# Attention: spread q and k splits, v rounded and split from its bank, rounded exponentials copied from the whole ones

## The chip, the core and the metric

The kernel runs on one core of a Trainium2 chip. The metric is the device time of one launch in microseconds (us), as the median of the runs. Engines are TensorE (PE in the profile; its weight loads are PEld), VectorE (DVE), ScalarE (ACT), GpSimd (POOL) and the queue SyncE (SP). Each takes its instructions in the order in which they were written, and waits on semaphores that others raise.

## The reference

A small language model: four layers of a convolutional token mixer, then multi-head causal attention whose keys and values come from a latent of rank 128, then a routed feed-forward part. Only attention is touched by the change. Of the reference, for B = 2 sequences of T = 2048 tokens, 16 heads of 64:

```python
k, v = (kv[..., :HD], kv[..., HD:])
q = (x @ w_q).reshape(Bx, Tx, N_HEAD, HEAD_SIZE)
att = jnp.einsum('bqhd,bkhd->bhqk', q, k) * scale
att = jnp.where(causal, att, -jnp.inf)
att = jax.nn.softmax(att, axis=-1)
y = jnp.einsum('bhqk,bkhd->bqhd', att, v)
```

Inputs and output are float32. TensorE's faster format (fp32r) keeps fewer bits, so the kernel splits most factors in a rounded part ("hi") and what is left ("lo") and multiplies hi by hi, hi by lo and lo by hi.

## The kernel before

Attention runs from about 950 to 2950 us of the span, in 33 **jobs**. A job attends one head of one sequence and at the same time prepares the next head; the first prepares only, the last attends only. The 8 pairs of heads give rounds of four jobs, hh = 0 to 3: seven rounds run as a loop, the last is written out behind it. In even jobs (hh = 0, 2) the next head is the second of its pair and the values of the next pair are projected. In odd jobs (hh = 1, 3) q and k of the next pair are projected.

A job has 40 **steps**, one for each tile of 128 keys by 512 queries under the causal mask: 4, 8, 12 and 16 steps for the four blocks of 512 queries. The last four tiles of each block lie on the diagonal and are 512, 384, 256 and 128 queries wide. At step s, TensorE makes the scores of the tile four steps ahead (LAG = 4; two matmuls, L1339 and L1340) into one of only two banks `ps_s`, then what the list `weave` adds, then the three matmuls that take tile s times the values into `ps_o` (L1351, L1352, L1354). ScalarE takes the exponential of the scores into `e` (L1233). For 16 tiles of a job, ACT_ROUNDS (4, 5, 7, 12, 14, 15, 17, 18, 24, 25, 27, 28, 30, 31, 33, 34), it takes it a second time from the same bank into the rounded `e_hi` (L1237), and POOL subtracts them into `e_lo` (L1138). For the other 24, POOL masks (L1151, diagonal tiles) and rounds (L1155), and VectorE subtracts (L1318). `scores_free` tells TensorE when a bank may be written again: after the second exponential on ACT_ROUNDS, else after the first.

`weave` puts the preparation of the next head on steps, the same list for every engine:

- "proj" (odd jobs, steps 0, 1, 3, 4, 6, 7, 9, 10): TensorE projects 512 columns of q or k into the one bank `ps_m` (L1382, L1385), ScalarE copies them out (L1209, L1211).
- "split" (steps 0, 2, 4, 6 of even and 2, 5, 8, 11 of odd jobs): for one block of 512 columns ScalarE writes the rounded q (L1223), the rounded k (L1224) and its copy on the other half of the partitions (L1225), VectorE writes the two low parts (L1281, L1284), and POOL a second copy of rounded q (L1168). ScalarE, VectorE and SP's transfer of the maxima wait there for the last value matmul of the job before (`pv_done`).
- "v" (even jobs, steps 13, 15, 17, 19): TensorE projects into `ps_m` (L1395), ScalarE copies to `v_raw` (L1216); one step later, "v_split", POOL rounds `v_raw` to `v_hi` (L1177) and VectorE subtracts to `v_lo` (L1289). TensorE may write `ps_m` again once ScalarE has copied it.
- "max" (40 units spread over the steps): TensorE makes scores of the next head without its low parts into a ring of three banks (L1412), VectorE reduces each to a row maximum (L1303, or L1299 with the mask). The first of a block waits for the low q and the second copy of k of that block.

## Time and profile before

| | |
|---|---|
| median of 3 runs | 3430.87 us (3425.61 to 3432.89) |
| the profiled execution | 3431.96 us, its span 3430.2 us |
| busy share of the span | PE 88%, DVE 75%, POOL 63%, ACT 56% |
| one round of four jobs (1488.0 to 1735.2 us) | 247.2 us |

The timeline views give for each instruction its start and duration on one engine and, in brackets, how long the engine sat idle before it and who ended that. Matmul rows overlap: a matmul of 512 columns is shown as 0.39 us, while the next can start 0.23 us later. So TensorE's idle time as listed is somewhat less than what it lost. ScalarE's rows overlap as well: 0.60 us each, while the next starts 0.48 us later.

### The profile page before, as it was taken

What the parts mean: (1) busy time and instruction counts of PE and PEld (TensorE: products, weight loads), DVE (VectorE), ACT (ScalarE), POOL (GpSimd) and SP (SyncE); (2) the same over time, 40 slices, a digit from 0 to 9 for tenths busy, and PEclk for the clock granted to TensorE, in tenths of its full rate; (3) what the DMA queues carried; (4) which work ended last, traced back from release to release, by engine and by line L of the source; (5) the groups of instructions that cost most, each with busy time, mean ns of one, the idle gap of its engine ahead of it and who ended that gap; (6) DMA issues with size and microseconds to landing.
All of it is one profiled execution on the core that took longest, in us unless ns stands there. A gap on an engine that the chain in (4) does not pass through costs nothing. (4 is left out here: it accounts for less than half of the span.)

```text
span 3430.2 us, 57717 instructions
## 1 busy us (share of the span) xinstructions
PE 3026.6 (88%) x13750; PEld 2186.3 (64%) x13750; DVE 2580.7 (75%) x4834; ACT 1922.4 (56%) x3650; POOL 2145.3 (63%) x2647
## 2 busy tenths in 40 slices
PE   6999999999679989989999989989999999688297
PEld 4677677776446666666666666666666666466186
DVE  6888888887577777777778778778778778465654
ACT  4555555555346666666667666666666666300164
POOL 4565657555437777777777777777778778400154
PEclk9999999999889999999999999999999999799599
DMA  4000100000100000000000000000000000342144
GB/s 136 7 13 1 31 1 25 1 1 13 63 6 12 13 10 10 15 8 14 11 10 14 10 11 14 9 12 12 11 12 12 9 11 9 108 143 104 61 123 90
DMA packets 138666, 100.70 MB, mean 29 GB/s; under 512 B 83936, under 2 KB 115936, under 8 KB 138080
## 3 DMA queue, kind: packets, MB, share of 16 engines
q1 hardware_dynamic: 120160, 74.78, 8.1%
q0 software_dynamic: 7680, 12.72, 1.9%
q10 hardware_dynamic: 10496, 9.51, 0.8%
q14 instruction: 209, 1.71, 0.4%
q8 instruction: 121, 1.98, 0.3%
HBM read 62.76 MB, written 34.21 MB: 28 GB/s over the span
## 5 line engine op out<-in xcount | busy, mean ns | idle before, releaser
L1233 ACT ACTIVATE at_e<-at_ps_s 128x512 f32<-128x512 f32 (+3 forms) x1280 | 675.4, 531 | 495.3 <-PE at_ps_s L1340 454.1
L1138 POOL TENSOR_TENSOR at_e_lo<-at_e,at_e_hi 128x512 fp32r<-128x512 f32 x512 | 699.6, 1374 | 205.5 <-ACT at_e_hi L1237 144.0
L1318 DVE TENSOR_TENSOR at_e_lo<-at_e,at_e_hi 128x512 fp32r<-128x512 f32 (+3 forms) x768 | 519.2, 676 | 117.1 <-POOL at_e_hi L1155 114.6
L1303 DVE TENSOR_REDUCE at_part_max<-at_ps_max 128x1 f32<-128x512 f32 x768 | 516.6, 684 | 100.6 <-PE at_ps_max L1412 93.3
L1412 PE MATMUL at_ps_max<-at_k_hh,at_q_hl 128*128 128x512 f32 (+3 forms) x1280 | 501.4, 409 | 81.9 <-DVE at_part_max L1303 51.6
L1155 POOL TENSOR_SCALAR at_e_hi<-at_e 128x512 fp32r<-128x512 f32 (+3 forms) x768 | 481.6, 627 | 135.4 <-POOL at_e L1151 97.7
L1339 PE MATMUL at_ps_s<-at_q_hl,at_k_hh 128*128 128x512 f32 (+3 forms) x1280 | 480.3, 375 | 45.5 <-ACT at_e_hi L1237 22.1
L1354 PE MATMUL at_ps_o<-at_e_lo,at_v_hi 128*66 128x512 f32 (+3 forms) x1280 | 468.6, 366 | 22.3 <-POOL at_e_lo L1138 14.5
L1351 PE MATMUL at_ps_o<-at_e_hi,at_v_lo 128*66 128x512 f32 (+3 forms) x1280 | 476.0, 372 | 0.5 <-POOL at_e_hi L1155 0.5
L1340 PE MATMUL at_ps_s<-at_q_hm,at_k_lo 128*128 128x512 f32 (+3 forms) x1280 | 471.4, 368 | 0.0
L1352 PE MATMUL at_ps_o<-at_e_hi,at_v_hi 128*66 128x512 f32 (+3 forms) x1280 | 464.1, 363 | 0.0
L470 DVE SCALAR_TENSOR_TENSOR tm_u<-tm_xin,tm_conv_w,tm_u 128x512 f32<-128x512 f32 x384 | 392.3, 1041 | 62.1 <-ACT tm_xin L350 53.0
L1412 PEld LDWEIGHTS at_ps_max<-at_k_hh,at_q_hl 128*128 128x128 f32 x1280 | 243.5, 192 | 183.9 <-DVE at_part_max L1303 75.7
L1339 PEld LDWEIGHTS at_ps_s<-at_q_hl,at_k_hh 128*128 128x128 f32 x1280 | 244.1, 191 | 155.2 <-ACT at_e_hi L1237 36.8
L1299 DVE CUSTOM_DVE_ANT_0 at_ps_max<-at_ps_max,at_mask_qk 128x128 f32<-128x128 f32 (+3 forms) x512 | 251.8, 494 | 72.3 <-PE at_ps_max L1412 64.5
L1237 ACT ACTIVATE at_e_hi<-at_ps_s 128x512 fp32r<-128x512 f32 x512 | 304.4, 594 | 0.0
L1340 PEld LDWEIGHTS at_ps_s<-at_q_hm,at_k_lo 128*128 128x128 f32 x1280 | 244.3, 191 | 39.2
L1354 PEld LDWEIGHTS at_ps_o<-at_e_lo,at_v_hi 128*66 128x66 f32 x1280 | 176.4, 138 | 127.2 <-DVE at_e_lo L1318 18.5
L324 POOL TENSOR_TENSOR tm_u<-tm_u,tm_gate 128x512 f32<-128x512 f32 x128 | 174.0, 1392 | 129.0 <-DVE tm_u L536 129.0
L1352 PEld LDWEIGHTS at_ps_o<-at_e_hi,at_v_hi 128*66 128x66 f32 x1280 | 176.7, 138 | 93.8 <-issue 10.9
L1151 POOL TENSOR_SCALAR_AFFINE_SELECT at_e<-at_e 128x128 f32<-128x128 f32 x512 | 185.3, 362 | 81.1 <-ACT at_e L1233 35.8
L621 PE MATMUL tm_ring_a<-tm_x_hi,tm_w_in_hi 128*128 128x512 f32 x512 | 219.4, 428 | 11.5 <-issue 6.7
(241 smaller groups left out, 5778.2 us busy)
## 6 DMA issues: line engine op xcount, KB each, us to landing
attention_t<-at_o_sb SPq DMA_DIRECT2D x128, 128.0 KB
ro_o_slab<-attention_t SPq DMA_DIRECT2D x8, 2048.0 KB, 11.0
ex_w_up<-in_w_up SPq DMA_DIRECT2D x8, 768.0 KB, 4.1
ex_w_dn<-in_w_dn SPq DMA_DIRECT2D x8, 768.0 KB, 5.9
tm_done<-in_w_in SPq DMA_DIRECT2D x8, 512.0 KB, 4.9
h_mixed<-tm_done SPq DMA_DIRECT2D x8, 512.0 KB, 2.8
la_rows<-h_mixed SPq DMA_DIRECT2D x8, 512.0 KB, 4.6
ro_rows<-h_mixed SPq DMA_DIRECT2D x8, 512.0 KB, 5.2
```

The source lines that it names most:

```text
L470: dve.scalar_tensor_tensor(out=acc, in0=xin[:, c, j:j + BLK], scalar=conv_w[:, l, c, j:j + 1], in1=acc, op0=ALU.mult, op1=ALU.add).then_in ...
L1138: pool.tensor_tensor(e_lo[sn % E_RING][:, off:], e[sn % E_RING][:, off:], e_hi[sn % E_RING][:, off:].bitcast(F32), ALU.subtract).then_inc( ...
L1155: pool.tensor_scalar(e_hi[sn % E_RING][:, off:], e[sn % E_RING][:, off:], 1.0, 1.0, ALU.mult, ALU.mult).then_inc(e_rounded_pool.sem, 1)
L1233: act.activation(e[sn % E_RING][:, off:], ps_s[sn % S_RING][:, off:], ACT.Exp, scale=SCALE).then_inc(e_ready.sem, 1)
L1303: dve.tensor_reduce(part_max[:, i, u:u + 1], ps_max[n % MAX_RING][:, 0:w], AX.X, ALU.max).then_inc(max_read.sem, 1)
L1318: dve.tensor_tensor(e_lo[sn % E_RING][:, off:], e[sn % E_RING][:, off:], e_hi[sn % E_RING][:, off:].bitcast(F32), ALU.subtract).then_inc(e ...
L1339: pe.matmul(out[:, off:], k_hh[h][:, keys], q_hl[h][:, queries], start=True, stop=False)
L1340: pe.matmul(out[:, off:], k_lo[h][:, keys], q_hm[h][:, queries], start=False, stop=True).then_inc(s_full.sem, 1)
L1351: pe.matmul(out[:, off:], v_lo[b][:, kc, h, :], e_hi[i][:, off:], start=(kc == 0), stop=False)
L1352: pe.matmul(out[:, off:], v_hi[b][:, kc, h, :], e_hi[i][:, off:], start=False, stop=False)
L1354: pe.matmul(out[:, off:], v_hi[b][:, kc, h, :], e_lo[i][:, off:], start=False, stop=(s in ENDS)).then_inc(pv_done.sem, 1)
L1412: pe.matmul(ps_max[n % MAX_RING][:, 0:w], q_hl[hn][:, i * P:(i + 1) * P], k_hh[hn][:, u * QB:u * QB + w], start=True, stop=True).then_inc( ...
```

## The change

- ACT_ROUNDS: `e_hi` is no longer a second exponential of the score bank but a copy of `e`, for which ScalarE waits until `e` is written. TensorE waits only for the exponential before it writes a bank again; `scores_free` is gone.
- The split of a block is spread over three steps, "q_round", then "k_round" and "q_low", then "k_low" and "q_copy". The blocks begin at steps 0, 2, 7, 12 of even jobs and 2, 5, 9, 13 of odd jobs. The max units start one step later.
- The wait for the last value matmul of the job before becomes one for its last scores (`s_full`).
- `v_raw` is gone: ScalarE writes `v_hi` straight from `ps_m`, VectorE subtracts reading `ps_m`, and TensorE writes `ps_m` again once that is done.

```diff
-            first, after = 3 if hh % 2 == 1 else 1, NP + NP // 2
+            after = NP + NP // 2
+            begun = (2, 5, 9, 13) if hh % 2 == 1 else (0, 2, 7, 12)
             for c in range(NQB):
-                at[first - 1 + (3 if hh % 2 == 1 else 2) * c].append(("split", c, c))
+                at[begun[c]].append(("q_round", c, c))
+                at[begun[c] + 1] += [("k_round", c, c), ("q_low", c, c)]
+                at[begun[c] + 2] += [("k_low", c, c), ("q_copy", c, c)]
...
-            last = NS - 2
+            first, last = begun[0] + 2, NS - 2
             for n, (i, u) in enumerate(UNITS):
-                s = max(first + n * (last - first) // NU, first + 3 * (i // KPQ))
+                s = max(first + n * (last - first) // NU, begun[i // KPQ] + 2)
...
-                sp.wait_ge(pv_done.sem, pv_done.done(g - 1))
+                sp.wait_ge(s_full.sem, s_full.done(g - 1))
...
-                            act.wait_ge(v_split.sem, v_split.done(jv, c - 1))
+                            act.wait_ge(pv_done.sem, pv_done.done(g - 1))
                             act.wait_ge(v_full.sem, v_full.done(jv, c + 1))
-                            act.activation(v_raw[c % 2][:], ps_m[:].rearrange("p (t h n) -> p t h n", t=KPQ, h=2),
-                                           ACT.Copy).then_inc(v_drained.sem, 1)
+                            act.activation(v_hi[bv][:, c * KPQ:(c + 1) * KPQ, :, 0:HD],
+                                           ps_m[:].rearrange("p (t h n) -> p t h n", t=KPQ, h=2),
+                                           ACT.Copy).then_inc(v_rounded.sem, 1)
...
-                            act.activation(e_hi[sn % E_RING][:, off:], ps_s[sn % S_RING][:, off:], ACT.Exp,
-                                           scale=SCALE).then_inc(e_rounded_act.sem, 1)
+                            act.wait_ge(e_ready.sem, e_ready.done(g + on, sn + 1))
+                            act.activation(e_hi[sn % E_RING][:, off:], e[sn % E_RING][:, off:],
+                                           ACT.Copy).then_inc(e_rounded_act.sem, 1)
...
-                pe.wait_ge(*scores_free(g, s - S_RING))
+                pe.wait_ge(e_ready.sem, e_ready.done(g, s - S_RING + 1))
...
-                            pe.wait_ge(v_drained.sem, v_drained.done(jv, c))
+                            pe.wait_ge(v_split.sem, v_split.done(jv, c))
```

Three places where the order on an engine changes. ScalarE, steps 0 and 1 of an even job (hh = 0), before:

```order
L1223 ACTIVATE at_q_hl1<-at_q_raw 64x512
L1224 ACTIVATE at_k_hh1<-at_k_raw 64x512
L1225 ACTIVATE at_k_hh1<-at_k_raw 64x512
L1230 ISA
L1232 REGISTER_ALU
L1233 ACTIVATE at_e4<-at_ps_s0 128x512
L1236 REGISTER_ALU
L1237 ACTIVATE at_e_hi4<-at_ps_s0 128x512
```

and after:

```order
L1211 ACTIVATE at_q_hl1<-at_q_raw 64x512
L1221 ISA
L1223 REGISTER_ALU
L1224 ACTIVATE at_e4<-at_ps_s0 128x512
L1227 REGISTER_ALU
L1229 ACTIVATE at_e_hi4<-at_e4 128x512
L1214 REGISTER_ALU
L1215 ACTIVATE at_k_hh1<-at_k_raw 64x512
L1216 ACTIVATE at_k_hh1<-at_k_raw 64x512
```

The two writes of k now stand behind the exponential and the rounded copy of tile 4.

POOL, the first steps of hh = 0, before, straight behind the branch of the loop:

```order
L1168 TENSOR_SCALAR at_q_hm1<-at_q_hl1 64x512
L1134 ISA
L1135 REGISTER_ALU
L1136 REGISTER_ALU
L1138 TENSOR_TENSOR at_e_lo4<-at_e4,at_e_hi4 128x512
L1134 REGISTER_ALU
L1135 REGISTER_ALU
L1136 REGISTER_ALU
L1138 TENSOR_TENSOR at_e_lo0<-at_e0,at_e_hi0 128x512
```

and after:

```order
L1132 TENSOR_TENSOR at_e_lo4<-at_e4,at_e_hi4 128x512
L1128 REGISTER_ALU
L1129 REGISTER_ALU
L1130 REGISTER_ALU
L1132 TENSOR_TENSOR at_e_lo0<-at_e0,at_e_hi0 128x512
L1139 REGISTER_ALU
L1141 REGISTER_ALU
L1149 TENSOR_SCALAR at_e_hi1<-at_e1 128x512
L1156 ISA
L1160 ISA
L1162 TENSOR_SCALAR at_q_hm1<-at_q_hl1 64x512
```

The copy of q now stands behind the low parts of tiles 4 and 5 and the rounding of tile 6.

VectorE, steps 13 and 14 of an even job, before:

```order
L1318 TENSOR_TENSOR at_e_lo1<-at_e1,at_e_hi1 128x512
L1288 ISA
L1289 TENSOR_TENSOR at_v_lo1<-at_v_raw0,at_v_hi1 128x8x64
L1295 REGISTER_ALU
L1303 TENSOR_REDUCE at_part_max<-at_ps_max0 128x1
```

and after:

```order
L1273 TENSOR_TENSOR at_q_hl1<-at_q_raw,at_q_hl1 64x512
L1289 REGISTER_ALU
L1297 TENSOR_REDUCE at_part_max<-at_ps_max1 128x1
L1311 REGISTER_ALU
L1312 TENSOR_TENSOR at_e_lo1<-at_e1,at_e_hi1 128x512
L1278 TENSOR_TENSOR at_k_lo1<-at_k_raw,at_k_hh1 64x512
L1282 ISA
L1283 TENSOR_TENSOR at_v_lo1<-at_ps_m,at_v_hi1 128x8x64
```

The low parts of q and k of the last block now stand around the low part of tile 16, ahead of the first low part of v.

## Rows read from the trace of the kernel before

**Rows 1.** The page, busy time of each engine.
```profile
PE 3026.6 (88%) x13750; PEld 2186.3 (64%) x13750; DVE 2580.7 (75%) x4834; ACT 1922.4 (56%) x3650; POOL 2145.3 (63%) x2647
```
**Rows 2.** Stretches: length, busy us by engine, granted clock, DMA; four jobs, hh 0 to 3.
```profile
core 0: us, PE busy (x) PEld busy (x) DVE busy (x) ACT busy (x) POOL busy (x), PEclk, DMA share, GB/s
1488.00:1554.60 66.60, 57.72 (x280) 42.10 (x279) 50.41 (x98) 39.97 (x79) 49.01 (x66) 0.95 0.07 10
1554.60:1613.90 59.30, 57.80 (x261) 39.47 (x259) 44.86 (x92) 40.65 (x78) 43.35 (x58) 1.00 0.07 12
1613.90:1674.70 60.80, 55.07 (x276) 40.37 (x274) 51.45 (x97) 39.03 (x77) 48.60 (x65) 0.97 0.08 14
1674.70:1735.20 60.50, 59.00 (x265) 40.27 (x264) 45.61 (x93) 41.33 (x80) 44.73 (x60) 1.00 0.07 10
```
**Rows 3.** Waits over attention: who for whom, us, times, longest.
```profile
ACT at_e L1233 <- PE at_ps_s L1340: 454.1, 670, 12.1
```
**Rows 4.** Timeline of TensorE, job hh = 2: start, us, instruction, idle before.
```profile
1617.24 0.53 PE L1412 MATMUL at_ps_max<-at_k_hh,at_q_hl 128*128 128x128 f32 x2 [1.39 <-DVE at_q_hl L1281]
...
1620.92 0.50 PE L1339 MATMUL at_ps_s<-at_q_hl,at_k_hh 128*128 128x512 f32 x1 [0.54 <-ACT at_e L1233]
...
1624.67 0.39 PE L1339 MATMUL at_ps_s<-at_q_hl,at_k_hh 128*128 128x256 f32 x1 [0.99 <-ACT at_e L1233]
...
1627.28 0.58 PE L1412 MATMUL at_ps_max<-at_k_hh,at_q_hl 128*128 128x256 f32 x1 [1.02 <-DVE at_part_max L1303]
...
1654.79 0.49 PE L1412 MATMUL at_ps_max<-at_k_hh,at_q_hl 128*128 128x512 f32 x1 [1.47 <-DVE at_part_max L1303]
```
**Rows 5.** Timeline of ScalarE, start of the same job.
```profile
1614.23 0.58 ACT L1244 ACTIVATE at_o_sb<-at_ps_o 66x512 f32<-66x512 f32 x1
1614.84 0.63 ACT L1223 ACTIVATE at_q_hl<-at_q_raw 64x512 fp32r<-64x512 f32 x1
...
1616.01 0.63 ACT L1225 ACTIVATE at_k_hh<-at_k_raw 64x512 fp32r<-64x512 f32 x1
1616.54 0.57 ACT L1233 ACTIVATE at_e<-at_ps_s 128x512 f32<-128x512 f32 x1
1617.02 0.58 ACT L1237 ACTIVATE at_e_hi<-at_ps_s 128x512 fp32r<-128x512 f32 x1
```
**Rows 6.** One line of the program, durations in ns (min/median/max).
```profile
L356 ACT ACTIVATE tm_w_in_hi<-tm_done x16: 612/624/629, 8.3 to 275.5; 128x512 fp32r<-128x512 f32 x16
...
L1289 DVE TENSOR_TENSOR at_v_lo<-at_v_raw,at_v_hi x64: 683/767/1779, 977.0 to 2765.8; 128x512 fp32r<-128x512 f32 x64
...
L1299 DVE CUSTOM_DVE_ANT_0 at_ps_max<-at_ps_max,at_mask_qk x512: 281/508/700, 961.3 to 2905.4; 128x128 f32<-128x128 f32 x43, 128x512 f32<-128x512 f32 x43, 128x384 f32<-128x384 f32 x43, 128x256 f32<-128x256 f32 x42
```
**Rows 7.** Timeline of POOL, end of one round and start of hh = 0.
```profile
1490.66 0.30 POOL L1155 TENSOR_SCALAR at_e_hi<-at_e 128x128 fp32r<-128x128 f32 x1 [0.20 <-POOL at_e L1151]
1496.57 0.61 POOL L1168 TENSOR_SCALAR at_q_hm<-at_q_hl 64x512 fp32r<-64x512 f32 x1 [5.62 <-issue]
1497.69 2.51 POOL L1138 TENSOR_TENSOR at_e_lo<-at_e,at_e_hi 128x512 fp32r<-128x512 f32 x2 [0.50 <-POOL at_q_hm L1168]
```
**Rows 8.** Timeline of TensorE in that job, hh = 0.
```profile
1499.00 0.45 PE L1354 MATMUL at_ps_o<-at_e_lo,at_v_hi 128*66 128x512 f32 x1 [2.42 <-POOL at_e_lo L1138]
...
1505.07 0.58 PE L1412 MATMUL at_ps_max<-at_k_hh,at_q_hl 128*128 128x256 f32 x1 [2.89 <-DVE at_part_max L1303]
```
**Rows 9.** Timeline of VectorE, jobs hh = 0 and hh = 2.
```profile
1502.56 1.73 DVE L1284 TENSOR_TENSOR at_k_lo<-at_k_raw,at_k_hh 64x512 fp32r<-64x512 f32 x1
...
1652.37 1.76 DVE L1289 TENSOR_TENSOR at_v_lo<-at_v_raw,at_v_hi 128x512 fp32r<-128x512 f32 x1
```
**Rows 10.** Timeline of POOL at the end of the second of these.
```profile
1650.66 2.93 POOL L1138 TENSOR_TENSOR at_e_lo<-at_e,at_e_hi 128x512 fp32r<-128x512 f32 x2
```
**Rows 11.** Timeline of TensorE in an odd job, hh = 3.
```profile
1680.86 0.50 PE L1339 MATMUL at_ps_s<-at_q_hl,at_k_hh 128*128 128x512 f32 x1 [0.32 <-ACT at_e_hi L1237]
...
1701.96 0.50 PE L1339 MATMUL at_ps_s<-at_q_hl,at_k_hh 128*128 128x512 f32 x1 [1.15 <-ACT at_e_hi L1237]
```

More of the change, by code:

```diff
@@ L914, in build_attention @@
         k_raw = sb("at_k_raw", [P, T])
-        v_raw = [sb(f"at_v_raw{i}", [P, KPQ, 2, HD]) for i in range(2)]
         q_hl = [sb(f"at_q_hl{h}", [P, T], F32R) for h in range(2)]
@@ L947, in build_attention @@
         v_full = steps("at_v_full", NQB)
-        v_drained = steps("at_v_drained", NQB)
         v_rounded = steps("at_v_rounded", NQB)
@@ L995, in rounded @@
             return e_rounded_pool.sem, e_rounded_pool.done(g, s + 1 - so_far(s, ACT_ROUNDS))
-        def scores_free(g, s):
-            if s % NS in ACT_ROUNDS:
-                return rounded(g, s)
-            return e_ready.sem, e_ready.done(g, s + 1)
         def projects_values(hh, rnd, runs):
@@ L1114, in _ @@
         def _(pool):
-            start(pool, [q_hi2, e_masked, e_rounded_pool, e_split_pool, v_rounded])
+            start(pool, [q_hi2, e_masked, e_rounded_pool, e_split_pool])
             pool.memset(mask_qk[:], 0.0).then_inc(zeroed, 1)
@@ L1157, in job @@
                     for what, n, c in todo[s]:
-                        if what == "split":
+                        if what == "q_copy":
                             cs = slice(c * QB, (c + 1) * QB)
@@ L1276, in job @@
                     for what, n, c in todo[s]:
-                        if what == "split":
+                        if what == "q_low":
                             cs = slice(c * QB, (c + 1) * QB)
-                            dve.wait_ge(pv_done.sem, pv_done.done(g - 1))
+                            dve.wait_ge(s_full.sem, s_full.done(g - 1))
                             dve.wait_ge(q_hi.sem, q_hi.done(g + 1, c + 1))
@@ L1282, in job @@
                                               ALU.subtract).then_inc(los.sem, 1)
+                        elif what == "k_low":
+                            cs = slice(c * QB, (c + 1) * QB)
                             dve.wait_ge(k_hi.sem, k_hi.done(g + 1, c + 1))
```

23 lines of the change are left out of this document (9 added, 14 removed).

## The prediction

> **What bounds the kernel now.** I read the page's busy shares first: TensorE is busy 88% of the span, the next engine 75% [rows 1]. Then the stretches, to see whether that holds job by job. Odd jobs take 59.3 and 60.5 us and keep TensorE busy for 57.8 and 59.0. Even jobs take 66.6 and 60.8 us with only 57.7 and 55.1 busy, at a mean granted clock of 0.95 and 0.97 against 1.00 [rows 2]. So TensorE's stream is the bound, and what can be won lies in stalls of the even jobs. ScalarE waits 454 us for scores [rows 3], but only because it is early: what counts is where TensorE waits for another engine. In the job hh = 2 those are 1.39 us (first max unit), 0.54 and 0.99 (scores of tiles 8 and 10, whose bank ScalarE has not read), 1.02 (a max unit at step 7) and 1.47 (one at step 23) [rows 4]. In hh = 0 a wait of 2.42 us for POOL's low part of tile 4 and one of 2.89 us at step 7 stand out [rows 8]. In an odd job there are 0.32 and 1.15 us [rows 11]. From step 24 to the end of a job TensorE has no wait of note in any of these jobs.
>
> **Splits spread, steps 0 to 6, even jobs.** ScalarE's slots are read from start to start: 0.61 for the copy of o, 0.53 for a write of q or k, 0.48 for an exponential [rows 5]. Before, q and both k writes (1.7 us) run in one piece before the exponential of tile 4, which therefore starts 2.3 us after the copy of o, and TensorE's first max waits for the second k. After, the order is q, exponential, rounded copy, k, k. The exponential of tile 4 starts 1.1 us sooner. But the second k now ends later: 0.6 (o) + 0.5 (q) + 0.65 (exponential, until the copy may start) + 0.55 (copy) + 0.55 + 0.63 = 3.5 us after the copy of o begins, against 2.4 before. TensorE gets to the max one step (1.15 us) later, so this stall stays at about 1.3 us. Behind it the same sum, carried on through tiles 5 to 10, puts the scores of tile 10 about 9.8 us after the copy of o begins, against 10.4 in the trace (1624.67 minus 1614.23). **Gain 0.7 us.** The wait on the last scores in place of the last value matmul gives nothing: ScalarE has the copy of o, which needs that last matmul, ahead of it in its queue, and VectorE and SP follow ScalarE.
>
> **Steps 7 to 12, even jobs.** Here POOL masks and rounds tiles 8 to 11 one after the other, VectorE follows, and a max unit waits behind both. The third and fourth blocks of q and k are split in just these steps; after, the third begins at 7 and the fourth at 12. VectorE's subtraction takes up to 1.73 us here instead of its median 0.69, while POOL works [rows 9], and POOL does two copies of q fewer before tile 11. I take the 1.02 us of hh = 2 as gone, and 2.89 us in hh = 0. With them goes the lower clock behind the stall: 0.97 over 60.8 us is 1.8 us lost, 0.95 over 66.6 us is 3.3 us lost [rows 2]. **Gain 2.8 us in hh = 2.** In hh = 0, 6.2 us, less 2 us because POOL stays behind from its late start (next point): **4.2 us**.
>
> **Start of the loop, hh = 0.** POOL's first instruction behind the loop's branch starts 5.62 us late for nothing that the profile shows, and it is the copy of q (0.61 us and a gap of 0.50), ahead of the low part of tile 4 for which TensorE waits 2.42 us [rows 7, 8]. After, the low part is first. I expect the late start unchanged and **1.1 us gained**, in seven jobs.
>
> **v from its bank, even jobs.** POOL loses four roundings. VectorE's subtraction takes 0.68 to 1.78 us now, 1.76 in the last of a job, and ends with POOL's low parts, which run from 1650.66 to 1653.59 [rows 6, 9, 10]; the max unit of step 23 waits behind it, 1.47 us [rows 4]. What it takes with one operand in PSUM is not in the trace. Its bounds are 0.7 us, by the nearest row of two inputs of which one is in PSUM (L1299, never above 0.70) and 1.78 us (both in SBUF) [rows 6]. I take 0.7, as that row never stretches while POOL works. The Trainium skill's page "SBUF — State Buffer" (section on the two separate sides) says why this could be: VectorE and GpSimd lock a shared port for a whole instruction where VectorE has two SBUF inputs, and one in PSUM is free of it; by it the last subtraction costs 0.7 and not 1.76. So **1.5 us gained** at step 23.
> Against it, TensorE's second projection (step 15) now waits for VectorE's first subtraction, and VectorE's queue has the low q of the last block, the low part of tile 16, which waits for POOL, and the low k ahead of it: three times 0.6 to 0.7 us at steps 13 and 14. Behind ScalarE's copy I get 0.7 us of stall; bounds 0 (VectorE is on time) and 2 us (it is held by POOL once more). Third and fourth have two steps (2.8 us) for a chain of 0.2 + 0.6 + 0.1 + 0.7 us. **Loss 0.7 us.**
>
> **Rounded copies from `e`.** The second exponential starts 0.48 us after the first [rows 5]. The copy must wait for its end, 0.57 to 0.60 us, and then for the semaphore. TensorE starts 0.06 us after ScalarE ends (it is the wait for `e_hi` in [rows 11]); POOL waiting for itself starts 0.20 us after its own end [rows 7]. No row shows ScalarE waiting for itself: between 0.05 and 0.20, and I take the lower third, 0.10. The copy's own slot is 0.53, as that of the other copies from SBUF. So a round takes 1.2 instead of 0.96 us of ScalarE, 16 times a job: 4 us of ScalarE's time in a job where it is busy for 40 [rows 2]. From step 24 on it is hidden behind TensorE's 1.38 us a step. The bank is let go 0.5 us sooner in return.
> The skill's page "VectorE: DVE Perf Modes" (section on the TRN2 errata) speaks against this edit: it charges ScalarE a larger fixed cost for a source in SBUF than for one in PSUM, 52 cycles of 1.2 GHz, an estimate of 0.04 us a copy and 0.7 us a job. The trace shows 0.624 us for such a copy [rows 6] against about 0.59 for the second exponential, so it agrees, and by either the cost stays small against the wait.
>
> **Odd jobs.** The 0.32 and 1.15 us waits for `e_hi` go: **gain 1.4 us**. But ScalarE has eight projections to copy in steps 0 to 10 besides. The first max now waits for a second k behind a projection copy (0.3 us), the scores of tile 10 for an exponential behind five such instructions (0.8), and the last split falls on steps 13 and 14, between the rounds of tiles 17 and 18, so that the scores of tile 20 wait (0.9): **loss 2.0**, net −0.6 us.
>
> **The sum.** hh = 0: 0.7 + 4.2 + 1.1 + 1.5 − 0.7 = 6.8 in seven jobs, and as hh = 2 in the first round; I take 0.8 off for stalls that TensorE, now earlier, meets in their place: 6.0. hh = 2: 0.7 + 2.8 + 1.5 − 0.7 = 4.3; the last one has no v and gets 3.5. Odd, 15 jobs with a next head: −0.6. In all 7 × 6.0 + 4.3 + 7 × 4.3 + 3.5 − 15 × 0.6 = 70.9. The semaphore at 0.10 instead of 0.05 us, where ScalarE is late (some four rounds a job, 31 jobs): −6. That leaves 65 us of 3431.96, the profiled execution, which is within 1.1 us of the median: **3366 us**.
>
> **Rivals.**
> *A larger gain.* Odd jobs lose nothing (+2.0 × 15 = 30 us) and VectorE is in time for v (+0.7 × 15 = 10): 3325 us. For it: ScalarE has idle time before each projection copy. Against: the order by queue as worked above.
> *The stalls only move.* Steps 7 to 12 stay bound by POOL and VectorE: hh = 2 jobs without any lower clock take no less time than those with it, so the clock may cost nothing there, and the max waits at step 7 turn into waits for low parts. Then 5.0 of the 70.9/8 per round go to nothing, and with v at 2 us a job the sum is about 5 to 10 us: 3427 us.
> *ScalarE becomes the bound: slower.* If it waits 0.20 us for itself and the copy is no shorter than 0.54, a round takes 1.34 us, 0.37 more than now. Eight rounds fall in steps 0 to 18, where its queue is fullest; were all of it on the path, 8 × 0.37 × 31 = 92 us against 71 gained: 3452 us. It decides above 0.29 us more a round, that is if the copy starts over 0.72 us after the exponential. For it: in the odd jobs TensorE already waits for `e_hi`. Against: ScalarE is busy 40 us of 60.
>
> **How the numbers follow.** Forecast 60% (3335 to 3415, from bounds of 0 to 2 us on v, 0.05 to 0.20 on the semaphore, and half or all of steps 7 to 12), larger gain 13%, stalls move 12%, slower 15%. 0.2% is 7 us, about what a measurement of this kernel can tell from no change. Faster by more: 60 + 13 + 2 = 75%; within: 10%; slower: 15%. The range leaves out the slower case and the far end of the larger gain: 3312 to 3435.
>
> **What would show it.** Right: even jobs of about 60.5 and 58 us, the wait at step 23 gone, no granted clock below 1.00 behind step 7, the new v subtraction at 0.7 us whatever POOL does, POOL's late start still there but followed by a low part. Wrong: TensorE waiting for v's low part by more than 1 us at step 15, the copy starting over 0.7 us after its exponential, or odd jobs over 61 us.

## The result: slower, and the profile after

| | before | after |
|---|---|---|
| median | 3431.88 us (3425.61 to 3442.81, 4 runs) | 3481.64 us (3476.68 to 3483.99, 4 runs) |
| span of the profiled execution | 3430.2 us | 3474.9 us |

The ratio is 1.0138, 95% interval 1.0116 to 1.0160: 48 us slower, where 65 us faster was forecast and the range ended at 3435.

The busy shares, from the page of the changed kernel, and then four jobs of the loop, hh = 0 to 3 (columns as in [rows 2]):

```profile
PE 3067.5 (88%) x13750; PEld 2192.2 (63%) x13750; DVE 2550.4 (73%) x4834; ACT 1985.4 (57%) x3650; POOL 2086.6 (60%) x2583
```

```profile
1498.40:1560.50 62.10, 56.75 (x276) 41.23 (x277) 49.28 (x99) 42.29 (x78) 45.61 (x62) 0.97 0.07 11
1560.50:1624.30 63.80, 60.34 (x258) 39.98 (x256) 44.31 (x89) 41.91 (x78) 42.97 (x58) 0.97 0.07 11
1624.30:1686.60 62.30, 57.05 (x282) 41.42 (x281) 50.00 (x101) 42.64 (x79) 45.96 (x63) 0.97 0.09 13
1686.60:1751.00 64.40, 60.77 (x261) 40.30 (x259) 44.96 (x92) 42.46 (x80) 43.61 (x60) 0.97 0.06 10
```

POOL works less, as planned, and TensorE is busy 41 us more with the same 13750 matmuls, 3067.5 against 3026.6. Every job now has a mean granted clock of 0.97; the odd ones had 1.00. From here on a job is measured from the last value matmul of its step 0 to that of the next job, as a median over the loop, in us ("after" is the changed kernel):

| kernel | hh 0 | hh 1 | hh 2 | hh 3 |
|---|---|---|---|---|
| before | 66.5 | 58.9 | 62.5 | 59.3 |
| after | 62.1 | 63.7 | 62.4 | 64.3 |

A round of the loop went from 247.2 to 252.5. The hh = 0 jobs gained 4.4 us, hh = 2 nothing, and the odd jobs lost 4.8 and 5.0. Summed job by job over the whole trace, the six hh = 0 jobs behind a back branch gained 26.6 us, the eight with hh = 2 lost 2.2, the 15 odd ones lost 65.8 and the hh = 0 job of the last round, which is written out behind the loop, lost 7.0. With 0.5 gained in the first round's hh = 0 job and 3.1 before it, that is the 45 us by which the spans differ. The odd jobs make the loss. The 7.0 us are mostly one stall: in the last round POOL sits idle for 5.53 us where nothing in the profile holds it up, and TensorE waits 4.80 us at step 10 for its rounding.

```profile
2781.41 0.29 POOL L1145 TENSOR_SCALAR_AFFINE_SELECT at_e<-at_e 128x128 f32<-128x128 f32 x1 [5.53 <-issue]
```

TensorE's waits over 0.3 us in an odd job (hh = 3; idle time in brackets):

```profile
1698.10 0.39 PE L1333 MATMUL at_ps_s<-at_q_hl,at_k_hh 128*128 128x256 f32 x1 [0.31 <-ACT at_e L1224]
...
1711.53 0.50 PE L1333 MATMUL at_ps_s<-at_q_hl,at_k_hh 128*128 128x512 f32 x1 [1.07 <-ACT at_e L1224]
...
1717.95 0.50 PE L1333 MATMUL at_ps_s<-at_q_hl,at_k_hh 128*128 128x512 f32 x1 [0.41 <-ACT at_e L1224]
...
1720.22 0.50 PE L1406 MATMUL at_ps_max<-at_k_hh,at_q_hl 128*128 128x512 f32 x1 [1.54 <-DVE at_part_max L1297]
```

That is 3.3 us, against 1.5 in [rows 11]. The second is at step 12. ScalarE's timeline there shows the third block, begun at step 9: its two writes of k stand behind the projection copy of step 10 and ahead of the exponential of tile 14, for which TensorE waits:

```profile
1709.08 0.60 ACT L1198 ACTIVATE at_k_raw<-at_ps_m 128x512 f32<-128x512 f32 x1 [0.61 <-PE at_ps_m L1379]
1709.58 0.62 ACT L1215 ACTIVATE at_k_hh<-at_k_raw 64x512 fp32r<-64x512 f32 x1
1710.22 0.63 ACT L1216 ACTIVATE at_k_hh<-at_k_raw 64x512 fp32r<-64x512 f32 x1
1710.88 0.60 ACT L1224 ACTIVATE at_e<-at_ps_s 128x512 f32<-128x512 f32 x1
1711.57 0.63 ACT L1229 ACTIVATE at_e_hi<-at_e 128x512 fp32r<-128x512 f32 x1
```

The last is at step 16. VectorE's queue there, and POOL's:

```profile
1716.98 1.75 DVE L1312 TENSOR_TENSOR at_e_lo<-at_e,at_e_hi 128x512 fp32r<-128x512 f32 x1 [1.96 <-POOL at_e_hi L1149]
1718.76 0.69 DVE L1273 TENSOR_TENSOR at_q_hl<-at_q_raw,at_q_hl 64x512 fp32r<-64x512 f32 x1
1719.48 0.69 DVE L1297 TENSOR_REDUCE at_part_max<-at_ps_max 128x1 f32<-128x512 f32 x1
```

```profile
1716.32 0.62 POOL L1149 TENSOR_SCALAR at_e_hi<-at_e 128x512 fp32r<-128x512 f32 x1
1716.91 1.28 POOL L1132 TENSOR_TENSOR at_e_lo<-at_e,at_e_hi 128x512 fp32r<-128x512 f32 x1
```

VectorE waits for POOL's rounding of tile 16, is then held while POOL subtracts (1.75 us instead of 0.69), and the low q of the fourth block, which the change put here, stands between it and the maximum whose bank TensorE needs.

Another part of the change bears on this step. The max units begin one step later and are spread over what is left, so the steps that have two of them move: in odd jobs from 3, 10, 17, 24 and 31 to 4, 9, 15, 21, 26 and 32, in even jobs from 1, 13 and 25 to 2, 11, 20 and 29. Step 15 of an odd job now has two, just ahead of the wait:

```profile
1716.39 0.45 PE L1406 MATMUL at_ps_max<-at_k_hh,at_q_hl 128*128 128x512 f32 x2
```

What the wait at step 16 costs is more than its 1.54 us. The stretches around it:

```profile
1718.00:1720.20 2.20, 0.68 (x2) 0.24 (x2) 2.14 (x4) 1.59 (x3) 1.60 (x2) 1.00 0.00 0
1720.20:1722.00 1.80, 1.78 (x6) 1.37 (x7) 1.80 (x5) 0.00 (x0) 1.53 (x3) 0.74 0.00 0
1722.00:1724.00 2.00, 2.00 (x7) 1.31 (x7) 1.96 (x3) 0.49 (x1) 1.40 (x3) 0.50 0.00 0
1724.00:1726.00 2.00, 2.00 (x11) 1.54 (x11) 1.62 (x4) 0.66 (x2) 1.61 (x5) 0.88 0.00 1
```

TensorE is busy 0.68 of 2.2 us, and behind that the granted clock is at its lower level (0.50, 1.2 GHz): 1.8 × 0.26 + 2 × 0.5 + 2 × 0.12 = 1.7 us more. So 1.9 us more of waits and 1.7 of clock make 3.6 of the 5.0 us. Of the rest, 1.0 us falls in steps 3 to 7, as a sum of one shorter and three longer steps.

The same view of hh = 2, where [rows 4] showed 1.39, 0.54, 0.99, 1.02 and 1.47:

```profile
1629.62 0.50 PE L1406 MATMUL at_ps_max<-at_k_hh,at_q_hl 128*128 128x128 f32 x2 [1.99 <-DVE at_q_hl L1273]
...
1641.90 0.50 PE L1406 MATMUL at_ps_max<-at_k_hh,at_q_hl 128*128 128x512 f32 x1 [0.30 <-DVE at_part_max L1293]
1644.41 0.50 PE L1406 MATMUL at_ps_max<-at_k_hh,at_q_hl 128*128 128x512 f32 x1 [2.00 <-DVE at_part_max L1297]
1652.64 1.16 PE L1389 MATMUL at_ps_m<-at_w_v,c_t 128*128 128x128 f32 x8 [0.57 <-DVE at_v_lo L1283]
```

The waits at steps 7 and 23 and those for scores are gone, but step 11 has one of 2.00 us, and the clock falls behind it as it did behind step 7. VectorE's timeline has the third block's low q and low k there, among the low parts of tiles 8 to 11, and step 11 now has two max units:

```profile
1640.64 0.69 DVE L1273 TENSOR_TENSOR at_q_hl<-at_q_raw,at_q_hl 64x512 fp32r<-64x512 f32 x1
...
1641.71 0.91 DVE L1312 TENSOR_TENSOR at_e_lo<-at_e,at_e_hi 128x128 fp32r<-128x128 f32 x1
1642.65 0.98 DVE L1278 TENSOR_TENSOR at_k_lo<-at_k_raw,at_k_hh 64x512 fp32r<-64x512 f32 x1
1643.66 0.69 DVE L1297 TENSOR_REDUCE at_part_max<-at_ps_max 128x1 f32<-128x512 f32 x1
```

### The profile page after: what moved, and what is told of

The parts are those of the page before. It is cut to its first block and busy times, and to the rows that moved or that the text cites. A ratio compares the mean times of both kernels' runs of the same rounds, so it can differ in the third digit from the quotient of the medians.

```text
span 3474.9 us, 58415 instructions
## 1 busy us (share of the span) xinstructions
PE 3067.5 (88%) x13750; PEld 2192.2 (63%) x13750; DVE 2550.4 (73%) x4834; ACT 1985.4 (57%) x3650; POOL 2086.6 (60%) x2583
## 5 line engine op out<-in xcount | busy, mean ns | idle before, releaser
L1132 POOL TENSOR_TENSOR at_e_lo<-at_e,at_e_hi 128x512 fp32r<-128x512 f32 x512 | 712.7, 1396 | 325.3 <-ACT at_e_hi L1229 270.4
L1297 DVE TENSOR_REDUCE at_part_max<-at_ps_max 128x1 f32<-128x512 f32 x768 | 523.9, 686 | 173.1 <-PE at_ps_max L1406 161.7
L1406 PE MATMUL at_ps_max<-at_k_hh,at_q_hl 128*128 128x512 f32 (+3 forms) x1280 | 489.8, 402 | 87.3 <-DVE at_part_max L1297 53.5
L1333 PE MATMUL at_ps_s<-at_q_hl,at_k_hh 128*128 128x512 f32 (+3 forms) x1280 | 488.0, 381 | 40.9 <-ACT at_e L1224 37.8
L1149 POOL TENSOR_SCALAR at_e_hi<-at_e 128x512 fp32r<-128x512 f32 (+3 forms) x768 | 445.1, 580 | 125.1 <-POOL at_e L1145 98.3
L1345 PE MATMUL at_ps_o<-at_e_hi,at_v_lo 128*66 128x512 f32 (+3 forms) x1280 | 486.6, 380 | 5.2 <-POOL at_e_hi L1149 4.8
L1229 ACT ACTIVATE at_e_hi<-at_e 128x512 fp32r<-128x512 f32 x512 | 323.6, 632 | 47.0
L1293 DVE CUSTOM_DVE_ANT_0 at_ps_max<-at_ps_max,at_mask_qk 128x128 f32<-128x128 f32 (+3 forms) x512 | 252.5, 493 | 84.9 <-PE at_ps_max L1406 81.2
L653 PE MATMUL tm_ring_d<-tm_w_out,tm_u 128*128 128x256 f32 x1024 | 227.2, 379 | 1.6 <-POOL tm_u L324 1.5
```

The lines of the kernel that those rows point to most:

```text
L1132: pool.tensor_tensor(e_lo[sn % E_RING][:, off:], e[sn % E_RING][:, off:], e_hi[sn % E_RING][:, off:].bitcast(F32), ALU.subtract).then_inc( ...
L1149: pool.tensor_scalar(e_hi[sn % E_RING][:, off:], e[sn % E_RING][:, off:], 1.0, 1.0, ALU.mult, ALU.mult).then_inc(e_rounded_pool.sem, 1)
L1297: dve.tensor_reduce(part_max[:, i, u:u + 1], ps_max[n % MAX_RING][:, 0:w], AX.X, ALU.max).then_inc(max_read.sem, 1)
L1333: pe.matmul(out[:, off:], k_hh[h][:, keys], q_hl[h][:, queries], start=True, stop=False)
L1345: pe.matmul(out[:, off:], v_lo[b][:, kc, h, :], e_hi[i][:, off:], start=(kc == 0), stop=False)
L1406: pe.matmul(ps_max[n % MAX_RING][:, 0:w], q_hl[hn][:, i * P:(i + 1) * P], k_hh[hn][:, u * QB:u * QB + w], start=True, stop=True).then_inc( ...
```

## The experiments

Ratios are to the kernel before, measured again beside each version, with the 95% interval; its median was then 3436 to 3440 us.

### One part alone

**a_only**: of the change only the rounded copies.

```diff
-                            act.activation(e_hi[sn % E_RING][:, off:], ps_s[sn % S_RING][:, off:], ACT.Exp,
-                                           scale=SCALE).then_inc(e_rounded_act.sem, 1)
+                            act.wait_ge(e_ready.sem, e_ready.done(g + on, sn + 1))
+                            act.activation(e_hi[sn % E_RING][:, off:], e[sn % E_RING][:, off:],
+                                           ACT.Copy).then_inc(e_rounded_act.sem, 1)
...
-                pe.wait_ge(*scores_free(g, s - S_RING))
+                pe.wait_ge(e_ready.sem, e_ready.done(g, s - S_RING + 1))
```

> The kernel before with one part of the change: the rounded exponential of the 16 tiles is a copy of the whole one, and TensorE writes a score bank again after the first exponential. Theory P (places: the new places of the q and k splits put work on VectorE where it is late) expects no loss from this part: within 10 us of before, odd jobs near 58 to 60 us, since the bank is free 0.5 us sooner and a rounding ends 0.2 us later. Theory C (copies: ScalarE and POOL become late through the copies) expects most of the 50 us here: 3465 us or more, odd jobs over 62 us.

3443.82 us, 1.0012 [1.0003, 1.0022]. The copies cost 4 us. The gain of 1.4 us in an odd job didn't come: where TensorE waited 1.15 us for `e_hi` [rows 11], it now waits as long for the exponential itself:

```profile
1703.10 0.50 PE L1334 MATMUL at_ps_s<-at_q_hl,at_k_hh 128*128 128x512 f32 x1 [1.14 <-ACT at_e L1227]
```

**b_only**: only the splits, their places and the `s_full` wait.

```diff
-                at[first - 1 + (3 if hh % 2 == 1 else 2) * c].append(("split", c, c))
+                at[begun[c]].append(("q_round", c, c))
+                at[begun[c] + 1] += [("k_round", c, c), ("q_low", c, c)]
+                at[begun[c] + 2] += [("k_low", c, c), ("q_copy", c, c)]
```

> The kernel before with only the splits of q and k spread over three steps and begun at steps 0, 2, 7, 12 and 2, 5, 9, 13 (and the wait for the last scores). Theory P expects most of the loss here: 3460 to 3490 us, with VectorE late at step 11 of even and 16 of odd jobs. Theory C expects a gain as forecast, 3390 to 3420 us.

3538.71 us, 1.0298 [1.0276, 1.0319]. Jobs of 68.6, 64.3, 64.7 and 65.1 us: this part costs 100 us alone, more than either expectation had.

**c_only**: only v, rounded by ScalarE from `ps_m` and split from it.

```diff
-                            act.activation(v_raw[c % 2][:], ps_m[:].rearrange("p (t h n) -> p t h n", t=KPQ, h=2),
-                                           ACT.Copy).then_inc(v_drained.sem, 1)
+                            act.activation(v_hi[bv][:, c * KPQ:(c + 1) * KPQ, :, 0:HD],
+                                           ps_m[:].rearrange("p (t h n) -> p t h n", t=KPQ, h=2),
+                                           ACT.Copy).then_inc(v_rounded.sem, 1)
```

> The kernel before with only v rounded by ScalarE straight from its bank and split by VectorE from it. My step for it was 1.5 us gained at step 23 less 0.7 us at step 15, in 16 even jobs: 10 to 25 us faster than before, 3407 to 3422 us, odd jobs unchanged at 58.9 us. A rival (TensorE's wait for VectorE at steps 15, 17 and 19 costs as much as is won) expects 3430 us or more. VectorE's subtraction from the bank should take 0.7 us throughout.

3388.59 us, 0.9860 [0.9840, 0.9880], 48 us faster, where 10 to 25 were expected: 61.5, 58.9, 60.7 and 59.3. **no_b** has both this and a_only's edit:

> The changed kernel with the splits of q and k put back in one piece at their old steps: v from its bank and rounded copies alone. Alone, v took 1.4% off and the copies added 0.1%. If parts add up: about 48 us less and 4 us more than before, 3390 to 3400 us. If the copies only pay once POOL and VectorE are relieved of v (the bank is free 0.5 us sooner), 3370 to 3385 us.

3396.35 us, 0.9874 [0.9850, 0.9898]. So the rounded copies add some 5 us here by the ratios, which is within their intervals, and 0.9 us a round in the traces. The changed kernel lies 1.0138 − 0.9874 = 2.6%, 91 us, above it: all of the loss is due to the second part, the splits with the places of the blocks and of the max units.

**no_d**: the changed kernel with the three waits on `pv_done`, as before.

```diff
-                            act.wait_ge(s_full.sem, s_full.done(g - 1))
+                            act.wait_ge(pv_done.sem, pv_done.done(g - 1))
```

> The changed kernel with its waits for the last scores of the job before put back to the last value matmul, on ScalarE, VectorE and SP. I expected this edit to do nothing, since ScalarE's copy of o, ahead in its queue, waits for that matmul anyway: within 5 us of the changed kernel. If it lets the splits start early, the time rises by 10 us or more.

3485.01 us, 1.0139 [1.0122, 1.0156]: the wait is worth nothing, as the prediction had it.

### The places of the blocks

All on the changed kernel, one line each. **old_places**:

```diff
-            begun = (2, 5, 9, 13) if hh % 2 == 1 else (0, 2, 7, 12)
+            begun = (2, 5, 8, 11) if hh % 2 == 1 else (0, 2, 4, 6)
```

> The changed kernel with the splits still in three pieces, but begun at the old steps, 2, 5, 8, 11 and 0, 2, 4, 6. Theory P expects the waits at step 16 of odd jobs to go (2.9 and 1.0 us a job, 16 jobs): about 3430 us or less. Theory C expects less than 15 us of difference to the changed kernel, 3467 to 3490 us.

3435.89 us, 0.9992 [0.9978, 1.0007], 50 us faster than the changed kernel; jobs of 61.9, 60.7, 62.5 and 62.0. Most of it comes from the odd jobs: (3.0 + 2.3) / 2 × 15 = 40 us. In hh = 3 one wait over 0.3 us is left, for scores at steps 13 and 14, and the clock behind it stays at 1.00:

```profile
1710.32 0.50 PE L1333 MATMUL at_ps_s<-at_q_hl,at_k_hh 128*128 128x512 f32 x1 [1.35 <-ACT at_e L1224]
```

```profile
1710.30:1712.00 1.70, 1.68 (x7) 1.27 (x8) 1.67 (x6) 1.57 (x3) 1.20 (x2) 1.00 0.03 8
```

The other 40 us (0.9992 − 0.9874) come with the splitting in three. It can't be told from these runs how much of that is the splitting and how much the max units: every version in three pieces has them a step later, with the doubled steps moved, and no version in one piece has. Some of it does fall on a doubled step: step 11 of the even jobs is 1.8 us (hh = 0) and 1.0 us (hh = 2) longer than in no_b, with waits of 0.5 and 0.7 us for a maximum, though no block is begun beyond step 6.

**late4**: fourth block at 20 and 21.

```diff
+            begun = (2, 5, 9, 20) if hh % 2 == 1 else (0, 2, 7, 21)
```

> The changed kernel with only the fourth block of splits moved, from step 13 to 20 in odd jobs and from 12 to 21 in even jobs. If the place of the fourth block in the queues of POOL and VectorE (beside the rounding of tile 16) makes the wait at step 16, odd jobs fall from 63.7 and 64.3 us to 60 to 61 us; even jobs keep their wait at step 11 (2.9 us), which belongs to the third block, and stay within 1.5 us: 40 to 55 us less than the changed kernel, 3427 to 3442 us. If the odd jobs stay over 62.5 us, something else in the change makes that wait.

3479.56 us, 1.0128 [1.0111, 1.0145]: missed. Odd jobs fell by 1.7 us, to 62.0 and 62.7, but the even ones rose by 1.4, to 63.3 and 64.0, with new waits at steps 23 and 29 (29 has two max units). In the odd jobs the waits at steps 12 and 16 stayed, 1.07 and 1.40 us. So the fourth block's low q accounts for little of the wait at step 16, and what these jobs gained is mostly the clock, which stays at 1.00 behind it.

**third8** tests the third block. Only the odd jobs' third block moved; the expectation is wrong where it says that fourth blocks moved too.

```diff
+            begun = (2, 5, 8, 13) if hh % 2 == 1 else (0, 2, 7, 12)
```

> The changed kernel with the third block of an odd job begun at step 8 instead of 9 (so that its k writes stand at step 9, away from the projection copy of step 10), its fourth at step 13 instead of 12 and, in even jobs, at 12 instead of 11. Theory (the waits of odd jobs at steps 12 and 16, 1.2 and 2.9 us in the changed kernel, come from the third block's writes beside the projection copy, and its late low parts): odd jobs fall by 1.3 to 3 us from 63.7 and 64.3, the kernel is 20 to 45 us shorter than the changed one, 3441 to 3466. Rival (the waits follow from the fourth block alone, or from the greater number of VectorE steps wherever they stand): within 10 us of the changed kernel, 3476 to 3496.

3460.19 us, 1.0058 [1.0037, 1.0079], 27 us below the changed kernel by the ratios. Odd jobs fell by 2.6 us, to 61.1 and 61.7: the wait at step 12 is gone, the maximum at step 16 comes in time for a shorter wait, and the clock stays up.

```profile
1720.28 0.50 PE L1406 MATMUL at_ps_max<-at_k_hh,at_q_hl 128*128 128x512 f32 x1 [0.69 <-DVE at_part_max L1297]
```

```profile
1624.30:1688.80 64.50, 57.71 (x282) 42.55 (x281) 50.87 (x101) 42.62 (x79) 46.11 (x64) 0.95 0.08 13
1688.80:1750.50 61.70, 59.59 (x261) 39.00 (x259) 46.47 (x92) 42.30 (x80) 43.65 (x60) 1.00 0.06 10
```

But hh = 2, of which nothing was moved, rose by 2.1 us. TensorE waits there 2.49 us for the first low part of v, where it waited 0.57, as POOL now begins its subtraction of tile 17 at 1650.36, ahead of VectorE's low k of the fourth block, and holds it. In the changed kernel VectorE began first, at 1651.18 against 1651.45, and took 0.69 us. In third8:

```profile
1650.74 1.64 DVE L1278 TENSOR_TENSOR at_k_lo<-at_k_raw,at_k_hh 64x512 fp32r<-64x512 f32 x1
```

**spread_odd20**: three pieces, but in odd jobs none on steps 11 to 19 (the expectation says 9 to 19, but the third block, begun at 8, still has pieces at 9 and 10).

```diff
+            begun = (2, 5, 8, 20) if hh % 2 == 1 else (0, 2, 4, 6)
```

> The changed kernel with the blocks begun at steps 2, 5, 8 and 20 of odd and 0, 2, 4 and 6 of even jobs: the splits stay in three pieces, but none falls on steps 9 to 19. Theory (the steps 7 to 16 of the changed kernel cost through the third and fourth block's places, and spreading by itself costs in steps 0 to 7): odd jobs lose another 1.4 us, the score waits of steps 13 and 14 with the blocks at 2, 5, 8, 11, so 59.3 and 60.6, the kernel about 3415 (3405 to 3425). Rival (spreading costs nothing where there is room): within 10 us of the one-piece version with the same places and exponentials taken twice, 3374.

3429.96 us, 0.9980 [0.9969, 0.9990]: both expectations missed. The wait for scores at step 14 is gone; one for a maximum at step 16, 0.65 us, is left. Jobs of 61.9, 60.0, 62.6 and 61.1. It is 1.7% (58 us) above the one-piece version with these places (c_odd20, below), of which the rounded copies are some 5. So with clear places too, three pieces and the moved max units together cost about 50 us.

### Which engine the pieces burden

**act_whole**: ScalarE's three writes of a block together again; VectorE and POOL as changed.

```diff
-                at[begun[c]].append(("q_round", c, c))
-                at[begun[c] + 1] += [("k_round", c, c), ("q_low", c, c)]
+                at[begun[c]] += [("q_round", c, c), ("k_round", c, c)]
+                at[begun[c] + 1].append(("q_low", c, c))
```

> The changed kernel with ScalarE's three writes of a split in one step again (k directly behind q), VectorE's and POOL's pieces left where the change put them. In one piece against three, at the old steps, the splits cost 40 us. If that is ScalarE's order (the second k comes behind an exponential and a rounded copy, and the first max waits for it), the waits at step 2 of even (1.1 and 2.3 us) and step 4 of odd jobs (0.6 us) shrink by half or more: 15 to 35 us less than the changed kernel, 3447 to 3467 us. If it is VectorE's and POOL's order, less than 10 us.

3472.74 us, 1.0104 [1.0088, 1.0121]: odd jobs gain 2.0 and 2.2 us (k is no longer behind the projection copy), hh = 2 loses 2.6, with a wait of 3.03 us for the first low part of v. It is 9 us less than the changed kernel by the medians and 12 by the ratios, where 15 to 35 were expected if ScalarE's order were the cause: as a whole it isn't.

**short_low**: VectorE's low parts of the odd jobs' fourth block and of hh = 2's third are made for 64 of 512 columns only.

```diff
+                            if runs and ((hh % 2 == 1 and c == 3) or (hh == 2 and c == 2)):
+                                cs = slice(c * QB, c * QB + 64)
```

> The changed kernel in which VectorE's two low parts are written for only 64 of the 512 columns: of the fourth block in odd jobs and of the third block in jobs hh = 2. The rest of the computation is as in the changed kernel. It takes about 1.2 us of VectorE (2 us with POOL in its way) off the place where a max unit waits. If VectorE being late is the cause, the waits at step 16 of odd jobs (2.9 us) and at step 11 of hh = 2 (2.9 us) fall by 1.2 us or more each, hh = 0 keeps its own at step 11: 25 to 50 us less than the changed kernel, 3432 to 3457 us. If ScalarE being late is the cause, they stay, and the time is within 10 us of the changed kernel's 3482 us.

3456.35 us, 1.0049 [1.0033, 1.0064]. hh = 2 fell by 2.3 us: without most of the low parts of its third block, most of the wait at step 11 is gone. The odd jobs fell by 0.4 and 0.7 only: shorter low parts of the fourth block don't help where the queue is already late from step 12. third8 reaches that, this doesn't.

### Why v's part gained twice what was worked out

c_only gains 48 us; the prediction's terms for v (1.5 − 0.7 us, 15 jobs) give 12, or 27 with the 1.8 us that hh = 2 shows. In hh = 0, 5.0 us went. POOL's late start behind the branch [rows 7] is no longer there, neither in c_only nor in the changed kernel. POOL has 681 instructions in the loop's body before, 663 in c_only (without waits on semaphores; the traces, which count these too, have 961 and 935 from branch to branch). **c_pad** adds 24 one-element memsets, 687 in all:

```diff
+                        elif what == "v_split":
+                            for k in range(3):
+                                pool.memset(pad[0:1, 12 * (hh // 2) + 3 * c + k:12 * (hh // 2) + 3 * c + k + 1], 0.0)
```

> v from its bank alone, with 24 writes of one element added to POOL's loop body, 3 at each step where it rounded v before. This is to tell two reasons of its gain apart. In before, POOL starts 4.3 to 6.4 us late in each of seven rounds; with v off POOL it does not. If this hangs on how long POOL's loop body is, the late start comes back and jobs hh = 0 take 65 to 67 us instead of 61.5: 3415 to 3425 us. If it hangs on the v rounding itself, hh = 0 stays at 61.5 us and the time at 3390 to 3398 us (the small writes cost 0.1 us each at most).

3413.55 us, 0.9925 [0.9900, 0.9949]. hh = 0 jobs take 66.2 us, the others what they took. POOL around the branch, in c_pad:

```profile
1485.39 0.30 POOL L1152 TENSOR_SCALAR at_e_hi<-at_e 128x128 fp32r<-128x128 f32 x1 [0.20 <-POOL at_e L1148]
1492.58 0.61 POOL L1165 TENSOR_SCALAR at_q_hm<-at_q_hl 64x512 fp32r<-64x512 f32 x1 [6.90 <-ACT at_q_hl L1217]
```

**c_pad8** and **c_pad48** have 8 and 48 memsets (671 and 711 instructions).

> The kernel before with v's part alone and 8 one-element memsets on POOL in the loop's body, one behind each subtraction of v: 671 instructions of POOL in the body, between the 663 without a late start and the 681 with one. If the late start grows with the body's length beyond some point, it is here small or partial, hh = 0 jobs 61.5 to 63 us; if it is all or nothing, they are 61.5 or 66 us. It tells on which side the step lies.

> The same with 48 memsets, 711 instructions of POOL in the loop's body. Theory (a longer body starts late): POOL's first instruction behind the branch is 4 us late or more and the hh = 0 jobs take 66 us or more, the others 59 to 61. Rival (it hangs on where the body's ends fall, not on its length): no late start, hh = 0 jobs about 61.5.

3382.82 and 3391.85 us, in one run each, hh = 0 jobs of 61.4 and 61.3: no late start in either. In c_pad48:

```profile
1483.70 0.30 POOL L1152 TENSOR_SCALAR at_e_hi<-at_e 128x128 fp32r<-128x128 f32 x1 [0.19 <-POOL at_e L1148]
1484.69 0.71 POOL L1165 TENSOR_SCALAR at_q_hm<-at_q_hl 64x512 fp32r<-64x512 f32 x1 [0.69 <-POOL at_e_hi L1152]
```

So it isn't the body's length: at the loop's six back branches POOL starts 4.3 to 7.2 us late with 680 (b_only), 681 and 687, and within 0.8 us with 662 (the changed kernel), 663, 671 and 711. It is all or nothing, and costs 25 us. The memsets also shift everything behind them in POOL's stream.

The traces show one thing that goes with it. In all 24 late starts (the kernel before, a_only, b_only, c_pad) an 8 KB transfer on the queue q14, which the profile calls "instruction", begins 0.07 to 0.33 us ahead of POOL's back branch and takes 2.9 to 3.9 us. In none of the 90 prompt starts of the other kernels is a transfer of this queue under way at the branch. At the end of the last round, where the branch is not taken, the transfer is there in the same four kernels too, and POOL goes on after 0.09 us in three of them (2.79 in b_only). So it looks as if POOL had begun to fetch the code behind the loop just ahead of the jump back, and had to see that fetch end before its own; no run tests this.

### A version that beats both

**c_late4** is c_only (splits in one piece) with the fourth block moved.

```diff
-                at[first - 1 + (3 if hh % 2 == 1 else 2) * c].append(("split", c, c))
+                at[((2, 5, 8, 20) if hh % 2 == 1 else (0, 2, 4, 21))[c]].append(("split", c, c))
```

> The kernel before with v from its bank, and of the splits, still in one piece, only the fourth block moved: from step 11 to 20 in odd jobs, from 6 to 21 in even jobs, where TensorE has no stall. Theory P (what matters is on which steps VectorE, ScalarE and POOL get the extra work of a split) expects the waits of odd jobs at step 13 (1.4 us) and of even jobs at steps 6 and 7 (1.2 and 1.2 to 1.7 us) to go: 40 us less than v alone, about 3350 us. If the late steps have no room after all, 3390 us or more, with new waits at steps 21 to 24.

3372.66 us, 0.9803 [0.9776, 0.9829]. Jobs of 61.7, 57.7, 61.6 and 58.1: 1.2 us gained in each odd job against c_only, 0.2 and 0.9 lost in the even ones, 16 us in all by the medians, where 40 were expected. **c_9_18** (even jobs at 0, 2, 9, 18) was to help these:

> As with the fourth block alone moved (v from its bank, splits in one piece; 3373 us), with the third block of even jobs at step 9 in place of 4 and the fourth at 18 in place of 21. Even jobs there still wait at steps 6 and 7 (1.3 and 1.7 us, the third block ahead of tiles 8 to 11) and at step 23 (1.1 us, the fourth ahead of three exponentials that ScalarE also rounds). If the places are the cause, both waits go: even jobs of 58 to 59.5 us, 3330 to 3350 us in all. If not, within 10 us of 3373.

3386.62 us, 0.9848 [0.9832, 0.9864], a miss: hh = 0 gained 1.0 against c_late4, hh = 2 lost 0.8, and by the ratios the whole is 15 us worse. **c_odd20** moves the fourth block in odd jobs alone:

```diff
+                at[((2, 5, 8, 20) if hh % 2 == 1 else (0, 2, 4, 6))[c]].append(("split", c, c))
```

> The kernel before with v rounded by ScalarE and split from its bank, splits in one piece, and only the odd jobs' fourth block begun at step 20 instead of 11. Theory (jobs add up: odd jobs 57.7 and 58.1 us as with both moved, even ones 61.5 and 60.7 as with v's part alone): 3388.6 less 14 odd jobs by 1.2 us, 3372 (3364 to 3380), with the even jobs' late block worth nothing. Rival (what is put late in an odd job is handed on to the even job behind it): even jobs over 62 us and 3380 to 3390.

3374.27 us, 0.9809 [0.9786, 0.9833], the sum of its parts, and the same as c_late4 within their intervals. Both are 1.9 to 2.0% faster than the kernel before and over 3% faster than the changed one. Four jobs of c_odd20; no clock below 1.00:

```profile
1477.00:1538.50 61.50, 56.01 (x280) 40.20 (x280) 50.32 (x98) 39.61 (x79) 45.75 (x62) 1.00 0.08 11
1538.50:1596.30 57.80, 57.45 (x255) 39.08 (x254) 43.63 (x90) 40.01 (x77) 43.22 (x57) 1.00 0.07 12
1596.30:1657.00 60.70, 55.32 (x284) 40.70 (x283) 50.31 (x101) 40.12 (x79) 45.93 (x63) 1.00 0.09 14
1657.00:1715.20 58.20, 57.85 (x261) 39.44 (x259) 43.99 (x92) 40.38 (x78) 44.00 (x59) 1.00 0.06 11
```

## Why the prediction was wrong, point by point

A gain of 65 us was forecast, and the span of the changed kernel is 45 us longer, 110 us off. The terms of the sum account for it as follows: the odd jobs are 57 us off, the hh = 2 jobs 36, the hh = 0 jobs 26, 13 of them in the last round. From their sum go the 6 us that the forecast took off apart for the copies, which the measured jobs contain, and 3 us gained ahead of the first job.

- **Odd jobs, the term that decides.** A net loss of 0.6 us a job was forecast, and the median loss was 4.9 (9 us forecast for the 15 jobs, 66 measured). Three things were missed. The third block was not worked through: moved from step 8 to 9, its k writes meet the projection copy of step 10 and hold the exponential of tile 14 (1.07 us; third8 takes it away). And the term followed ScalarE's queue only. At steps 14 to 16 VectorE's is the one that counts: a low part that waits for POOL, is held by POOL's subtraction, and has the low q behind it (1.54 us, and 1.7 us of lower clock). Without the fourth block there 1.40 us of the wait were left (late4), without the late third block 0.69 (third8). And the max units were taken as one step later and no more: step 15 has two of them now. What that costs no run shows alone.
- **The wait for `e_hi` in odd jobs, "gain 1.4".** Nothing: 1.15 us for `e_hi` became 1.14 for `e` (a_only). With the second exponential out of the wait, the first one was as late, since the three writes of the fourth block stand ahead of it in ScalarE's queue.
- **Steps 7 to 12, even jobs, "gain 2.8 in hh = 2".** Failed. Moving the third block from step 4 to 7 put its low parts among those of tiles 8 to 11: the wait moved from step 7 (1.02) to step 11 (2.00), and the clock's loss with it. That is the rival "the stalls only move", which was costed at 3427 and had its cost too low. It left out that a moved stall can be longer, and it took 5.0 us a round off where the terms for these steps are 2.8 and 4.2: with 7.0 its own sum would have come to about 3441. Step 11 also has two max units now, and how much of the 2.00 us is theirs is open. In hh = 0 4.4 us were gained in all, where 6.0 were forecast, and they came with POOL's start, which was to stay late.
- **Steps 0 to 6.** The first max was to wait as before, 1.3 us; it waits 1.99 in hh = 2 and 0.82 in hh = 0. The waits for the scores of tiles 8 and 10 (0.54, 0.99) are gone in hh = 2. Of the forecast 0.7 us that leaves 0.5 + 1.0 − 0.6 = 0.9 there, so this term came out near in size by luck, not by its parts.
- **v.** Right, and on the low side. The subtraction takes 0.68 to 0.69 us in all 64 cases, whatever POOL does; the wait at step 23 is gone; the one at step 15 is 0.57 where 0.7 was forecast. Alone it gives hh = 2 1.8 us, where 0.8 was worked out. The trace agrees with the rule cited from the Trainium skill's page "SBUF — State Buffer": 28 of the 64 ran while POOL subtracted, and none took over 0.693 us, while VectorE's low part of tile 16, with both inputs in SBUF, was stretched to 1.75 us.
- **POOL's late start "unchanged".** Wrong: it went, worth 25 us (c_pad against c_only), so without it the changed kernel would have lost still more. Of the 1.1 us a round that was to come from the order behind it nothing can be told.
- **The rounded copies.** Right in price. From its exponential's start the copy starts 0.69 us later (1710.88 to 1711.57; 0.57 to 0.60 and 0.10 were taken), and the next starts 0.53 behind it. −6 us was forecast, and 4 (a_only) and 5 (no_b against c_only, within the intervals) were measured. The rival "ScalarE becomes the bound" named the right sign by a mechanism that isn't there.
- **The `s_full` wait.** Right: nothing (no_d).

```profile
L1229 ACT ACTIVATE at_e_hi<-at_e x512: 629/632/637, 996.0 to 2985.9; 128x512 fp32r<-128x512 f32 x171
```

```profile
L1283 DVE TENSOR_TENSOR at_v_lo<-at_ps_m,at_v_hi x64: 680/684/693, 969.6 to 2805.3; 128x512 fp32r<-128x512 f32 x64
```

The first of these two rows is the copy's durations (min/median/max in ns), the second v's subtraction, of the changed kernel.

Of the signs named ahead, one of the "wrong" ones came, odd jobs over 61 us. Of the "right" ones, the wait at step 23 was gone and the subtraction of v took 0.7 us; the even jobs of 60.5 and 58 us, the clock of 1.00 and the late start of POOL didn't come. What stays open: why three pieces cost 1.6 to 2.3 us in an odd job even with the old places (old_places against no_b), and as much in hh = 2. In the odd jobs step 3 is 0.9 us shorter and step 4 0.7 longer, as the two max units of step 3 now stand at step 4. Beyond that steps 6, 7 and 26 are 0.4 to 0.6 longer, and 26 is one of the new steps with two max units. No run takes the splitting and the max units apart.
